# Moving the first loads of an eight-core transformer kernel behind its first query transfers

**Trace summary.** The page is one execution under the profiler, slowest core; times in us unless marked ns, Lnnn a source line. Parts: engine busy times, 40 slices in busy tenths (PEclk is TensorE's granted clock), DMA queues, the critical chain, the costliest instruction groups (busy, mean ns, idle before and its releaser), DMA issues.

```text
span 493.4 us, 16172 instructions; the slowest of 8 cores (486.4 to 493.4 us)
## 1 busy us (share of the span) xinstructions
PE 440.0 (89%) x6321; PEld 238.8 (48%) x6321; DVE 387.8 (79%) x1058; ACT 358.2 (73%) x989; POOL 222.3 (45%) x487
## 2 busy tenths in 40 slices
PE   6798998898998988998989998989998999978887
PEld 5423445633445623455523456423456433347786
DVE  5569996599996599994699985799975799986552
ACT  2469995499994499984599983699973799955341
POOL 5805466523566442566343566214556354452100
PEclk9859999999999999999999999999999999999999
DMA  6426200012000112000111000130021100000000
GB/s 164 125 77 182 67 5 17 19 27 86 4 10 11 23 27 83 3 15 7 29 32 72 3 19 8 27 99 1 3 73 45 26 15 2 3 1 2 1 12 11
DMA packets 26619, 17.70 MB, mean 36 GB/s; under 512 B 21784, under 2 KB 23204, under 8 KB 26160
## 3 DMA queue, kind: packets, MB, share of 16 engines
q1 hardware_dynamic: 26328, 16.63, 12.5%
q10 hardware_dynamic: 216, 0.05, 0.1%
HBM read 11.69 MB, written 0.26 MB: 24 GB/s over the span
## 4 chain that ended last, share of the span: by engine, by line
PE 39%; ACT 21%; DVE 18%; POOL 13%; issue 6%; DMA 2%; ACTq 0%; SPq 0%; POOLq 0%; DVEq 0%
ACT ex L901 17%; DVE negmax L658 11%; PE m L960 8%; PE sc L1068 7%; PE mean L1087 6%; POOL rstd L444 4%; PE mean L1010 2%; PE sc L960 2%; PE sc L1126 2%; PE m L1155 2%; PE m L1126 2%; PE sc L997 2%; POOL t L516 2%; POOL t L522 2%; PE m L1191 1%
## 5 line engine op out<-in xcount | busy, mean ns | idle before, releaser
L901 ACT ACTIVATE ex<-sc,negmax 128x512 f32<-128x512 f32 x384 | 260.2, 720 | 27.0 <-DVE negmax L658 26.2
L658 DVE TENSOR_REDUCE negmax<-sc 128x1 f32<-128x512 f32 x384 | 247.0, 679 | 19.4 <-PE sc L1068 17.2
L1068 PE MATMUL sc<-kb,qb 96*32 96x512 bf16 x1536 | 140.6, 393 | 18.7 <-ACT ex L901 14.1
L1087 PE MATMUL mean<-ex,rw 128*32 128x512 f32 x768 | 101.0, 600 | 1.4 <-POOL rw L509 1.1
L1068 PEld LDWEIGHTS sc<-kb,qb 96*32 96x32 bf16 x1536 | 40.3, 95 | 117.1 <-ACT ex L901 83.4
L509 POOL TENSOR_TENSOR rw<-sel_sb,zinv 128x128 f32<-128x128 f32 x90 | 35.9, 399 | 129.7 <-DVE zinv L663 129.6
L901 ACT ACTIVATION_READ_ACCUMULATOR ex<-sc,negmax 128x1 f32 x384 | 91.4, 238 | 0.0
L444 POOL TENSOR_TENSOR rstd<-veps,nhalf 128x1 f32<-128x1 f32 x80 | 44.6, 560 | 72.2 <-DVE veps L607 71.8
L1010 PE MATMUL mean<-lay_sb 128*128 128x256 bf16 x236 | 43.8, 287 | 0.0
L854 ACT ACTIVATE kb<-m 96x512 bf16<-96x512 f32 x17 | 10.0, 590 | 27.7 <-PE m L997 26.0
L997 PEld LDWEIGHTS m<-kp,lay_sb 128*96 128x96 bf16 x408 | 24.9, 125 | 6.4 <-POOL kf L480 4.2
(11 more groups left out here) (176 smaller groups left out, 681.9 us busy)
## 6 DMA issues: line engine op xcount, KB each, us to landing
qb<-qp SPq DMA_DIRECT2D x285, 16.0 KB
row<-rows SPq DMA_DIRECT2D x6, 448.0 KB, 4.2
fh_raw<-fh SPq DMA_DIRECT2D x2, 1024.0 KB, 5.3
w_sb<-w1t SPq DMA_DIRECT2D x6, 256.0 KB, 3.4
w_sb<-w2t SPq DMA_DIRECT2D x6, 256.0 KB, 3.6
g_sb<-gmat SPq DMA_DIRECT2D x1, 1024.0 KB, 11.9
wqk_sb<-wqk SPq DMA_DIRECT2D x1, 640.0 KB, 4.6
lay_sb<-lay SPq DMA_DIRECT2D x1, 576.0 KB, 5.8
```

The source lines that it names most:

```text
L658: nc.vector.tensor_reduce(negmax[:, s % RT:s % RT + 1], sc[s % NS][:, :], AX, ALU.max, negate=True).then_inc(max_ready, 1)
L901: nc.scalar.activation(ex[:, s % ET, :], sc[s % NS][:, :], ACT.Exp, bias=negmax[:, c:c + 1], accum_out=zsum[:, c:c + 1]).then_inc(exp_read ...
L1068: ins = nc.tensor.matmul(sc[s % NS][h * QS:h * QS + QS, :], qb[t % 2][:, h % 2, 2 * g + h // 2, q0:q0 + QS], kb[t % 2][:, 2 * g + h // 2, ...
L1087: ins = nc.tensor.matmul(mean[n * QS:(n + 1) * QS, :], rw[:, s % RT, :], ex[:, s % ET, :], start=(g == 0), stop=(g == NG - 1))
```

**Old kernel.**

- time, median of 3 (lowest to highest): 493.15 us (492.88 to 494.98)
- profiled execution, time / span of its slowest core (core 3): 495.2 / 493.4 us
- spans of cores 0 to 7: 490.3, 488.0, 491.6, 493.4, 487.4, 489.8, 488.0, 486.4 us
- granted TensorE clock, mean, cores 0 to 7: 0.993, 1.0, 0.99, 0.986, 1.0, 0.993, 1.0, 1.0
- busy on core 3: PE / DVE / ACT / POOL: 440.0 / 387.8 / 358.2 / 222.3 us
- distance matrix: size, issue to landing: 1,024 KB, 11.9 us

**Reference program.**

```python
def layer(h, p):
    q = (h @ wq.T + bq_).reshape(bh, sl, H, DH)
    k = (h @ wk.T + bk_).reshape(bh, sl, H, DH)
    scores = jnp.einsum('blhd,bmhd->bhlm', q, k) * inv_sqrt_d
    w_avg = jax.nn.softmax(scores, axis=-1).mean(axis=1)
    new_w = jax.nn.softmax(CSCALE * w_avg + rel[None], axis=-1)
    sa = jnp.einsum('blm,bme->ble', new_w, h)
    h1 = _ln(h + sa, l1w, l1b)
    h2 = _ln(h1, l2w, l2b)
    ff = jax.nn.relu(h2 @ w1.T + b1_) @ w2.T + b2_
    return (_ln(h2 + ff, l3w, l3b), None)
x = x + six_layers(_layernorm(x))
x = x + ffn(_layernorm(x))
```

**Change tried.** SyncE issues the distance matrix and layer 0's weights (in this order) after block 0's query transfers instead of ahead of them. The matrix has a semaphore of its own, `g_loaded`, awaited at its first use; VectorE and GpSimd wait for layer 0's weights at tile 8 (in every layer) instead of ahead of tile 0. ScalarE issues a fourth of block 0's transfers.

```diff
-        first_loaded, ident_loaded, const_loaded = sem("first_loaded"), sem("ident_loaded"), sem("const_loaded")
+        first_loaded, ident_loaded, const_loaded, g_loaded = (sem(n) for n in ("first_loaded", "ident_loaded", "const_loaded", "g_loaded"))
...
-        ACT_LOADS = ((0, 1), (1, 1), (3, 1))
+        ACT_LOADS = ((0, 1), (1, 1), (3, 1), (5, 1))
...
             sp.dma_start(up_lay_sb[:, :], up_lay.bitcast(bf16)).then_inc(up_bias_loaded, 16)
-            load_layer(0)
-            sp.dma_start(g_sb[:, :, :, :], gmat).then_inc(const_loaded, 16)
             for i in range(NT):
                 load_queries(0, i)
+                if i == 0:
+                    sp.dma_start(g_sb[:, :, :, :], gmat).then_inc(g_loaded, 16)
+                    load_layer(0)
                 if i == 1:
                     sp.dma_start(wqk_sb[:, 1:D, :, :], wqk[:, 1:D, :, :]).then_inc(later_loaded, 16)
...
             split_up_bias()
-            gp.wait_ge(const_loaded, 32)
+            gp.wait_ge(const_loaded, 16)
...
                     j = tile_at(slot)
-                    if j == 0:
+                    if j == 2 * NS:
                         gp.wait_ge(layer_loaded[t % 2], 48 * (t // 2) + 48)
...
                     dve.wait_ge(turned, t + 1 if turned is left_ewt else b + 1)
+                    if t == 0:
+                        dve.wait_ge(g_loaded, 16)
...
-            dve.wait_ge(const_loaded, 32)
             for t in range(D):
-                dve.wait_ge(layer_loaded[t % 2], 48 * (t // 2) + 48)
                 for slot in slots(t):
                     j = tile_at(slot)
                     if j is not None:
+                        if j == NS * 2:
+                            dve.wait_ge(layer_loaded[t % 2], 48 * (t // 2) + 48)
                         score_max(t, j)
...
             queries(0, 3)
+            load_first_queries(*ACT_LOADS[3])
             lay_low(0, 2)
```

**Outcome.** The edit cost 0.79% of the run time.

The kernel got slower: 497.69 us median of 18 runs (493.06 to 499.07) against 493.11; the ratio of the means is 1.0079, 95% interval 1.0055 to 1.0103. Every ratio here leaves out runs in a slower state, in which the cores of one die show a lower clock (one run of before, at 525.81 us, is taken to be such a run). The profiled execution took 497.81 us, its slowest core, core 1, had a span of 496.0 us and a mean clock of 0.986. Seven of the eight cores were 5 us and more ahead of it. In 12 of the 18 runs the slowest core has that same mean clock, and these runs took 496.32 to 499.07 us; the other six took 493.06 to 495.34 us.

A forecast was written before the change was run, and what follows sets the result against it. The first 35 us were taken as what the change acts on, the slowest core as setting the time: 488.0 - 3.3 = 484.7, plus 1.8 from span to time = 486.5, plus 0.5 for tile 8 = 487.0 us; range 484.5 to 490.0.

The forecast's parts named there:

- The last query transfer lands at about 18 us, and the idle stretch goes with it.: Block 0's start: with 2 MB less queued ahead, the last query transfer lands near 18 us, removing TensorE's 3.3 us wait.
- The idle stretch costs clock.: After TensorE's 3.26 us idle before the first score tile, the profiled core's granted clock is 0.50 until 34 us.
- The 7 to 8 us forecast for core 3: Profiled core, block 0's first eleven tiles: 3.3 us wait gone plus 4 to 5 us from faster tiles.
- The cores at a clock of 1.00 save the wait of 3.3 us, so 488.0 becomes 484.7.: Cores whose clock stayed at 1.00 took up to 488.0 us and save only the opening wait, 3.3 us.
- Half a microsecond for tile 8.: Added for VectorE waiting at tile 8, near 24.5 us, for layer weights landing about then: 0.5 us.
- The rival, weights or queries 3 us late and the clock falling at tile 8 or 16, 491 to 493 us: The 2 MB run beside block 1's transfers, stalling VectorE then TensorE: no gain; no chance of its own stated.

**Why the prediction was wrong.**

Forecast was 487.0 us (484.5 to 490.0), faster, with a chance of 0.03 for slower; measured 497.69 us, ratio 1.0079. The main cause is a transfer that the change moved to ScalarE. It stands there behind block 3's query copy, so on some cores it is issued just after SyncE's 1 MB distance matrix: on the slowest core 0.20 us after it, to land 7.18 us later. TensorE idled 3.98 us, started the first tile at 23.91 us instead of 18.3 to 19.1 as on the other seven cores, and its clock fell to 0.50. The time is that of the slowest core. With that transfer given back to SyncE, and the layer weights awaited at tile 16 instead of 8, the kernel took 492.21 us, ratio 0.9981; with the weights at tile 16 but the transfer on ScalarE, 495.29 us, ratio 1.0066. That is 0.85% or 4.2 us for the transfer; with the wait left at tile 8 it is 0.46% or 2.3 us (1.0079 against 1.0033). When it was issued behind the matrix on every core, all eight were late and the kernel took 499.90 us, ratio 1.0138. A mean clock of 0.986 or less on the slowest core, as on this late core, is found in 12 of 18 runs of the changed kernel, in all four with the transfer always behind, and in none of 31 with it back on SyncE; the kernel before, whose transfers stand behind the matrix in SyncE's queue, shows it in 6 of 36.

The second cause is the wait for layer weights at tile 8. The rows of layer 0, the last part of these weights, landed at 25.5 to 27.4 us on the cores that were in time, VectorE stood 1.1 to 2.8 us, and the clock fell on four of the seven. With the transfer on SyncE and this wait kept, the kernel took 494.53 us, ratio 1.0033: 0.52% or 2.6 us more than without the wait. With the late transfer in place the wait costs 0.13%, 0.6 us (1.0079 against 1.0066), which is within the intervals. So the two do not add up (together 0.98%, 4.8 us): on the late core the rows had landed before tile 8, and only the slowest core counts.

Step by step:

- *The last query transfer lands at about 18 us, and the idle stretch goes with it.* Right on seven cores, wrong on the eighth, which sets the time. The step looked at SyncE's queue alone and counted the move to ScalarE only as one issue less on SyncE. That one transfer would be issued by another engine, behind that engine's own work, within a microsecond of the matrix, was in the diff and not in the sum. In the kernel before, the transfer that TensorE waited for was issued at 15.97 us, not at 15.66 as the step has it (there the issue ahead of it still ran); it landed 5.42 us later, at 21.39. The Trainium skill, page "DMA: Bandwidth & Descriptors", section "Issuing engines are not separate DMA queues", says that transfers issued by different engines run on the same 16 DMA engines and interleave; the trace agrees, with 7.18 us for 16 KB issued beside 1 MB.
- *The idle stretch costs clock.* Right: with 3.98 us of idle time the clock was 0.50 from 28 to 34 us, and with no core late and no wait at tile 8 it was 1.00 on all eight up to 44 us. The 7 to 8 us forecast for core 3 came then too: it reached block 0's first product with the matrix at 36.31 us instead of 44.30. In the changed kernel, with the wait at tile 8, it was 39.92.
- *The cores at a clock of 1.00 save the wait of 3.3 us, so 488.0 becomes 484.7.* Wrong: 3.26 us was the wait of the slowest core. The cores with a clock of 1.00 before idled 0 to 0.9 us at that place (cores 4 and 6 not at all) and started at 19.2 to 20.4 us. With both losses taken out, all eight cores reached block 0's first product with the matrix at 36.2 to 37.8 us, against 37.2 to 38.3 us on those four before, and the spans of cores whose clock stayed at 1.00 were 485.7 to 487.5 us, hardly below the 486.4 to 488.0 of before. So the floor was some 2 to 3 us higher than summed. The slowest core, 489.9 us, lay above that: it lost 2 to 3 us after that product, and why stays open.
- *Half a microsecond for tile 8.* Mis-sized: 1.1 to 2.8 us of wait, and a fall of the clock on top. The layer weights were expected at 24.5 us; the rows, issued at 17.3 to 17.7 us on the cores in time, landed 8 to 10 us after their issue.
- *The rival, weights or queries 3 us late and the clock falling at tile 8 or 16, 491 to 493 us*, named the second cause, but its price was too low even for that cause alone, which measured 494.53 us, and the first cause was missing. Its tile 16 part is small: with the matrix and the layer weights issued behind block 1's queries too, the wait for these was gone, and the time was 491.96 us against 492.21.

**What to carry to other kernels.**

When a transfer changes the engine that issues it, compare the time at which that engine reaches it with the issue of every large transfer on other queues, core by core: 16 KB issued 0.2 us on the wrong side of a 1 MB load took 7 us to land here. Before summing a gain, read the wait on the cores that are not the slowest; what the slowest core loses is not there to be gained on the others. A wait that is moved later still costs if it stands ahead of the real first use: the layer weights could be awaited as late as tile 28, and moving the wait from tile 8 to tile 16 took the stall away.

**What the runs showed that was not expected.**

A 16 KB transfer issued by ScalarE, 0.20 to 1.6 us behind a 1 MB one of SyncE, landed 5.4 to 9.1 us later, while those issued 0.16 to 0.21 us ahead of it caused no wait. It is not the matrix alone that counts: in the ten late cases that were profiled the transfer landed together with the last load that SyncE had issued ahead of it, or later. Behind the matrix alone, on core 1 of the changed kernel, it landed at 23.77 us and the matrix at 23.5; where ScalarE came 1.6 us behind, after the layer weights too, it landed at 25.56, the matrix at 20.7 and the rows at 25.3. The Trainium skill, page "DMA: Bandwidth & Descriptors", section "Queues, rings and completion order", says that the increment of a semaphore lands only after every earlier write of the same DMA engine, across its queues. No run here tells the landing of the data from that of the increment, so whether this rule or the sharing of the engines made the delay stays open.

Some cores lose 2 to 4 us later on, near SyncE's late loads, which start later than before (on core 0 the first is issued at 42.37 us in the changed kernel instead of 40.46). With the fourth transfer back on SyncE and the wait left at tile 8, core 7 was the slowest at 493.8 us although its first tile started at 18.32 us. Its timeline and stretches:

```profile
59.17 0.86 PE L963 MATMUL m<-w_sb,relu 128*32 128x128 f32 x11 [3.25 <-issue]
```

```profile
50.00:56.00 6.00, 5.74 (x121) 3.71 (x117) 5.58 (x14) 6.00 (x18) 2.36 (x6) 1.00 0.96 241
56.00:62.00 6.00, 2.83 (x27) 1.89 (x29) 1.44 (x6) 1.19 (x4) 2.02 (x5) 0.72 0.16 43
```

TensorE stands 3.25 us on nothing that the profile names, in the middle of a run of products, right behind a stretch in which the DMA engines are 0.96 busy; then the clock falls. With the matrix and the layer weights issued behind block 1's queries, core 3 has such a stop of 2.33 us:

```profile
55.57 0.53 PE L962 MATMUL m<-w_sb,relu 128*32 128x128 f32 x11 [2.33 <-issue]
```

Between 38 and 64 us, stops of over 0.9 us of this kind are on none of the eight cores of the kernel before, whose DMA share from 50 to 56 us is 0.30 to 0.71. They are on two cores after the change (core 0, the one with 453.7 us behind block 0's first product, stands 2.70 us) and on five when three transfers are on ScalarE and the wait stays at tile 8. So part of what is put down to the wait at tile 8 may come through these stops; that is not shown. They are not bound to that wait: with the layer weights awaited at tile 16, core 5 has one of 3.25 us with the transfer on ScalarE, and two cores have one with it on SyncE. Nor does a high DMA share bring them by itself: after the change the two cores that stop have 0.51 and 0.55 from 50 to 56 us, and cores 5 and 7, with 0.98 and 0.97, do not stop. What TensorE waits for there was not tried.
